# Attention stage of a four-layer kernel: query hand-over scheduled at other tiles

### Which function is being tuned?

```
x = x + L0(gn(x))      # depthwise 3x3 gives q, k, v; 8 heads of 16; each query sees an
                       # 8 x 8 window of keys (dilation 2, stride 2); softmax; 1x1 projection
x = x + L1(gn(x))      # message passing over rows, down and up
x = x + L2(gn(x))      # 3x3 convolution
x = x + L3(gn(x))      # deformable convolution
```

```
logits = jnp.einsum('bijnd,bipjqnd->bijnpq', q * scale, k_win)
attn = jax.nn.softmax(logits.reshape(B, H, W, HEADS, KS * KS), axis=-1)
attn = attn.reshape(B, H, W, HEADS, KS, KS)
out = jnp.einsum('bijnpq,bipjqnd->bijnd', attn, v_win)
...
out = jnp.einsum('bchw,oc->bohw', out, proj_w[:, :, 0, 0]) + proj_b[None, :, None, None]
```

### What was edited?

The rounding of row tr moves from tiles 6tr-11 and 6tr-9 to 6tr-15 and 6tr-13 (row 6: 6tr-12 and 6tr-10; row 2: tiles 0 and 1), and `query_rest` follows one tile behind. In the sync loop the first send moves from 6tr-7 to 6tr-11, the second from 6tr-4 to 6tr-8, and the last slots from 6tr-3 to 6tr-4 (row 6: first send 28, second 31, last slots 33). The first slots stay at 6tr-5 and the restored x at 6tr. The late taps of a row move from tiles 0, 3, 5 to 1, 3, 5.

```diff
-        TAP_TILES = (0, 3, 5)
+        TAP_TILES = (1, 3, 5)
+        QUERY_BAND = 2 * (Q_BANDS - 1)
+
+        def round_slots(tr):
+
+            if tr == 2:
+                return 0, 1
+            first = TC * tr - (12 if tr == QUERY_BAND else 15)
+            return first, first + 2
+
+        def queries_at(tr):
+
+            a, b = round_slots(tr)
+            return dict(out0=a + 4, out=b + 5, first=TC * tr - 5, last=max(b + 7, TC * tr - 4), x=TC * tr)
...
-                tr, tc = divmod(n - VBUFS + 2, TC)
-                if 1 <= tr < TR - 1 and tc == 0:
-                    queries_out(tr + 1)
-                if 1 <= tr < TR - 1 and tc == 1:
-                    queries_last(tr + 1)
-                if 1 <= tr < TR - 1 and tc == 4:
-                    x_in(tr + 1)
-                if 0 <= tr < TR - 2 and tc == 3:
-                    queries_out0(tr + 2)
-                if 0 <= tr < TR - 2 and tc == 5:
-                    queries_first(tr + 2)
+                for tr in range(2, TR):
+                    at = queries_at(tr)
+                    if n == at["out0"]:
+                        queries_out0(tr)
+                    if n == at["out"]:
+                        queries_out(tr)
+                    if n == at["first"]:
+                        queries_first(tr)
+                    if n == at["last"]:
+                        queries_last(tr)
+                    if n == at["x"]:
+                        x_in(tr)
...
-                if tc in (2, 4) and tr < TR - 2:
-                    query_rest(tr + 2, (tc - 2) // 2)
+                for r in range(2, TR):
+                    for j in range(2):
+                        if n == round_slots(r)[j] + 1:
+                            query_rest(r, j)
...
-                tr, tc = divmod(n, TC)
-                if tc in (1, 3) and tr < TR - 2:
-                    query_round(tr + 2, (tc - 1) // 2)
+                for r in range(2, TR):
+                    for j in range(2):
+                        if n == round_slots(r)[j]:
+                            query_round(r, j)
```

### Where does the old version spend its time?

One profiled execution on the slowest core, in us unless ns is written; L12 is line 12 of the kernel. 1 busy time (PEld: TensorE's weight loads), 2 busy tenths in 40 slices (PEclk: granted clock), 3 DMA queues, 4 the chain that ended last, 5 costly groups with the idle time before them and its releaser, 6 DMA issues.

```text
span 1245.4 us, 36400 instructions; the slowest of 8 cores (1226.6 to 1245.4 us)
## 1 busy us (share of the span) xinstructions
PE 1107.7 (89%) x15964; PEld 964.6 (77%) x15964; DVE 776.7 (62%) x1233; ACT 457.9 (37%) x923; POOL 467.7 (38%) x485
## 2 busy tenths in 40 slices
PE   0976999999997998999998997999669999999997
PEld 0643888888886888888888886555469999999997
DVE  6855788688872111112333334655569999999997
ACT  1444788688875000001100000100145555565542
POOL 1445686123212500001000000646147777777752
PEclk9987999799998999999999999999889999999999
DMA  9569677687734000000000000000000000000000
GB/s 241 109 148 227 122 145 144 135 148 152 148 61 188 3 3 3 2 3 3 2 3 3 3 3 2 1 1 1 0 1 1 1 1 1 8 1 2 8 1 7
DMA packets 60709, 63.27 MB, mean 51 GB/s; under 512 B 15527, under 2 KB 56337, under 8 KB 60039
## 3 DMA queue, kind: packets, MB, share of 16 engines
q1 hardware_dynamic: 53015, 56.57, 20.9%
q10 hardware_dynamic: 7040, 3.02, 1.1%
q0 software_dynamic: 496, 1.35, 0.5%
HBM read 50.24 MB, written 10.69 MB: 49 GB/s over the span
## 4 chain that ended last, share of the span: by engine, by line
PE 78%; DVE 8%; issue 5%; DMA 5%; SPq 2%; ACT 1%; DVEq 1%; POOL 1%; ACTq 0%; POOLq 0%
PE ps L1337 26%; PE ps L1457 15%; PE ps L1374 8%; PE ps L1442 6%; PE ps L1273 5%; PE ps L1260 4%; DVE pad L1671 4%; PE ps L1188 3%; PE ps L1248 3%; PE ps L1303 2%; DMA XG<-in_x 1%; DMA qparts<-work 1%; PE ps L1298 1%; PE ps L1478 1%; DMA pad<-qparts 1%
## 5 line engine op out<-in xcount | busy, mean ns | idle before, releaser
L1337 PE MATMUL ps<-pad,w1T 128*64 128x95 f32 (+4 forms) x6840 | 319.1, 247 | 34.3 <-DVE pad L1671 34.3
L1337 PEld LDWEIGHTS ps<-pad,w1T 128*64 128x64 f32 x6840 | 284.7, 137 | 69.0 <-DVE pad L1671 67.2
L1457 PE MATMUL ps<-Fwin,pad 128*128 128x176 f32 x1296 | 219.8, 316 | 6.5 <-issue 6.5
L1671 DVE SCALAR_TENSOR_TENSOR pad<-ps,pad 128x96 f32<-128x96 f32 x190 | 49.0, 258 | 276.9 <-PE ps L1337 276.9
L1457 PEld LDWEIGHTS ps<-Fwin,pad 128*128 128x128 f32 x1296 | 195.4, 191 | 8.4 <-issue 8.1
L817 POOL TENSOR_TENSOR pad<-pad 128x768 f32<-128x768 f32 x108 | 160.2, 1484 | 84.7 <-PE ps L1442 63.6
L1094 ACT ACTIVATE pad<-ps 128x384 f32<-128x384 f32 x216 | 94.5, 489 | 85.4 <-PE ps L1442 85.2
L733 POOL TENSOR_TENSOR work<-pad 128x392 f32<-128x392 f32 (+1 forms) x52 | 49.2, 976 | 192.1 <-DVE pad L1557 192.1
L1622 DVE TENSOR_REDUCE pad<-ps 128x8 f32<-128x968 f32 x72 | 83.6, 1162 | 45.1 <-PE ps L1248 45.1
L849 ACT ACTIVATE tiny<-tiny 128x1 f32<-128x1 f32 x4 | 0.8, 204 | 299.2 <-DVE tiny L1548 299.2
L1442 PE MATMUL ps<-cst,pad 128*128 128x128 f32 x693 | 97.6, 276 | 4.9 <-DVE pad L1855 3.0
(11 more groups left out here) (230 smaller groups left out, 1628.7 us busy)
## 6 DMA issues: line engine op xcount, KB each, us to landing
pad<-qparts SPq DMA_DIRECT2D x72, 192.0 KB, 5.3
pad<-values SPq DMA_DIRECT2D x132, 64.3 KB
XG<-in_x SPq DMA_DIRECT2D x4, 1152.0 KB, 13.1
qparts<-work SPq DMA_DIRECT2D x12, 384.0 KB, 6.9
XG<-in_x SPq DMA_DIRECT2D x12, 384.0 KB, 4.1
work<-in_L_conv_feat_s SPq DMA_DIRECT2D x1, 4096.0 KB
work<-kparts SPq DMA_DIRECT2D x36, 96.0 KB, 6.3
qparts<-work SPq DMA_DIRECT2D x12, 192.0 KB, 4.1
```

The lines of the kernel that those rows point to most:

```text
L1337: m = mm(ps[o, bank, lo:hi], w1T[:, t, o], rows[:, src, t + lo:t + hi], start=False, stop=(t == 8))
L1457: i = mm(ps[:, 3 * (c % 2) + j // 2, 256 * (j % 2):256 * (j % 2) + WINS * CPG], PTS[(2 * c + j // 3) % 4][0:WK, 128 * (j % 3):128 * (j % 3 ...
L1671: V.scalar_tensor_tensor(out=rw, in0=ps[:, bank, 0:W].unsqueeze(1), scalar=0.0, in1=rw, op0=ALU.max, op1=ALU.add).then_inc(S["row_new"], 1)
```

### What were the times without the change?

| | |
|---|---|
| time, median of 3 runs | 1241.9 us (1241.33 to 1242.11) |
| profiled execution: its own time, its span | 1247.24 us, 1245.4 us (core 5, the slowest of 8) |
| spans of the cores 0 to 7 | 1233.7, 1234.2, 1238.2, 1231.9, 1226.6, 1245.4, 1228.0, 1236.2 us |
| busy over the span | PE 89%, DVE 62%, ACT 37%, POOL 38% |
| scores of the first and last tile, core 5 | start at 118.3 and 364.6 us |
| DMA share, 16 engines, core 5, in slices of about 25 us from 124 to 350 us | 0.61 to 0.88 |

### What happened to the run time?

The edit hardly moved the run time (+0.48%).

| | before | after |
|---|---|---|
| time, median of 20 runs each | 1241.09 us | 1246.89 us |
| ratio, 95% interval | | 1.0048 (1.0026 to 1.0069) |
| profiled execution: time, span | 1247.24, 1245.4 us | 1246.84, 1245.0 us |
| first to last maxima of scores, mean of 8 cores | 237.9 us | 241.9 us |

What follows compares the result with a forecast made beforehand. TensorE bounds attention while operands arrive; where the change acts, the query hand-over does. Core 5 without waits: 1245.4 - 11.8 = 1233.6 us; slowest core near 1233, run time about 2 us above span: 1235.5 us, range 1231 to 1241.

Steps and rivals of the forecast that it cites:

- The query hand-over bounds the stage where a core waits: Attention stage: rounding, split, send to DRAM and fetch into slots set the end; one wait of about 2 us on core 5.
- The 8.5 us send: Second send of a row on core 5, 8.53 us; sent at 6tr-8, it would hide behind four tiles (13 us).
- Nothing is added or removed: Whole change: the same transfers and taps, so core 5 would end at 1233.6 us and the slowest core stay near 1233.
- The way to the other side: Attention stage: neighbouring rows' transfers bunch, late values or slots drop the clock on most cores; about 1248 us, slower 0.07.
- The chance of 0.07: The forecast's chance that the changed kernel is slower; faster by over 0.2% had 0.82, within 0.2% 0.11.
- Core 5's 11.8 us: Attention stage: core 5 lasts 11.8 us longer than undisturbed core 4, taken as the gain once waits and slow tiles go.
- four slow tiles: Core 5, behind the slot wait: about four tiles at 2.3 us more each, with the wait 11 to 12 us.

Runs made afterwards that it cites:

- The 128 consecutive waits for one raised semaphore: The changed kernel with 128 waits for a long raised semaphore put into TensorE's program right before the attention stage; 1246.5 us, one run.

### Why was the prediction wrong?

The prediction said 1235.5 us, 1231 to 1241, faster with 0.82. The median was 1246.89 us, slower by 0.5%.

**The main cause.** The queries of a tile row reach TensorE by six transfers, the slots. By fetching the last three slots of a row only 4.3 us behind the first three, instead of 12.2 us, the change delays the DMA packets that carry TensorE's own instructions. TensorE then stands still for 1.6 to 2.4 us in tile 26 on all eight cores, and for up to 1.5 us in tiles 13, 15, 43, 49 and 62 on some, and on four of the eight its granted clock falls to 0.50 behind the stop of tile 26. The attention stage took 241.9 us in the mean of cores against 237.9 us; from the start of its last value matmul both kernels took the same, 873.8 and 873.7 us. With the last slots put back by one step and all else kept, the stop in tile 26 vanished on all eight cores and the stage took 236.7 us. With that done for row 5 (tiles 30 to 35) only, it also vanished on all eight, most stops of the other rows stayed, and the median time was 1241.8 us (six runs) against 1249.9 us (11 runs) for the changed kernel measured beside it. This stop is the larger part and not all: with the last slots of every row put back, the mean of the eight cores' spans was still 1234.7 us, against 1231.5 us for the kernel before.

**The query hand-over bounds the stage where a core waits: right.** The waits for the slots, seen on six of eight cores of the kernel before (0.2 to 2.3 us), were gone on all eight. The 8.5 us send did hide behind four tiles.

**"Nothing is added or removed", so no core gets slower: this is the step that failed.** The sum only took waits away and put the cost of the transfers' new times at nothing. The bytes are the same, but the late send had kept two groups of transfers apart. Without its wait they run together, and beside them runs a transfer that isn't in the kernel's code at all: an instruction packet of 16,384 bytes, one about every 7 us. In the kernel before, the packet of tile 26 started 8.1 to 10.6 us behind the one ahead of it and landed 1.9 to 3.4 us ahead of its matmul. In the changed kernel it started 10.6 to 13.6 us behind, and TensorE waited for it and went on 1.4 to 1.6 us after it had landed. On four cores the lead had been only 1.9 to 2.2 us, so by these numbers a few tenths of a microsecond were enough.

**The way to the other side was named, with the wrong victim.** It said that neighbouring transfers would bunch and give about 1248 us through late values or slots. The bunching came, and the clock fell somewhere in the stage on six of eight cores, but no core waited for values or slots over 0.4 us in the profiled execution. That the time came near its price is in part luck, as the price was for another wait. The chance of 0.07 was small for a stage in which the DMA engines' share was already 0.61 to 0.88 in slices of 25 us.

**The size of the gain was taken from one core of one execution.** Core 5's 11.8 us stood in an execution of 1247.24 us, 6 us above the median of the kernel before. The prediction took 6.4 us off the median run for it, and no row shows that the median run held such a wait. The wait itself was also priced too high, at 11 to 12 us with four slow tiles. The four steps from tile 29 to tile 33 took 22.5 us instead of 13.0 us, the wait included: 9.5 us, with three slow tiles behind the wait. A second wait of 0.9 us, at tile 66, and a slower start made up the rest of the 11.8 us. (The mean of 233.5 us over 71 steps is 3.29 us, not 3.28.) Even with the tile 26 stop away, the kernel with the last slots put back measured 1.0023 (0.9991 to 1.0054) of the kernel before; in its profile one core still lost 10 us in the stage, with two other packet stops.

The Trainium skill's page "Runtime: NRT & Kernel Launch", section "Instruction fetch mechanics", says that each sequencer refills its instruction memory in 16 KiB blocks of 256 instructions over a DMA queue of its own. This trace agrees: 16,384-byte packets on queue 8, and stops at multiples of 256 records from each other, give or take one. It also says that fetch is hidden by the rate of issue; here it was not, with up to 2.4 us exposed, and the measurement decides.

What stays open: why a packet starts up to 6.6 us late while the slots are in flight, on which of the 16 engines, and what costs the 3 us that stay with the last slots put back; that kernel stops in tiles 15, 45 and 49. With only rounding, rest and taps early the mean of the cores' spans was 1233.0 us, 1.5 us above the kernel before, and the early sends added 1.7 us to that. Neither step alone is clear of the scatter of eight runs.

### What carries over to other kernels?

When transfers are started earlier, look at what they now run beside, not only at what waits for them; a wait can be what spaces two groups. A stop called "issue" in the middle of unconditional matmuls, at the same instruction on every core, and at numbers that are equal modulo 256, points to a late instruction packet: spread the DMA load around it. Here one step of 3.25 us for three transfers was enough. Read the gain from all cores and several executions, not from the slowest core of one profile.

### What did the runs show of the hardware?

- TensorE's program came in 126 packets of 16,384 bytes, about one each 7 us in this stage. Between 125 and 350 us the seven profiles have 100 stops of TensorE of over 0.37 us that no semaphore ended, and all 100 lie at records 187 or 188 modulo 256; at each of them it went on 1.3 to 2.0 us after the packet had landed. A packet that landed as close without a stop was seen too (1.3 us, in tile 13 on core 5 of the kernel before). The slack is small even without a stop: in the median over the packets of the stage a packet landed 4.0 to 4.4 us ahead of the first instruction that needed it, and never more than 10 us.
- A stop of 1.8 us cost about 6.4 us on core 5: tile 26 took 7.5 us and tile 27 5.4 us from weighing to weighing, against 3.25 us, at a granted clock of 0.50, the lower of the two levels, 1.2 GHz. The clock didn't fall behind each stop: on core 4 it stayed at 1.00 behind 1.56 us, and tile 26 cost 1.7 us.
- The 128 consecutive waits for one raised semaphore left only 64 records in TensorE's trace, and the packet borders moved by 64 instructions.
